# A decoder layer on one core: the four transposes of the expert input go ahead of the state products on TensorE

### What is the reference?

```python
x = _layernorm(x + mamba2(x))            # in-projection, 4-tap conv, silu, chunked state scan, gate, out-projection
x = _layernorm(x + cross_attention(x, ctx_1024))   # 16 heads of 8, 77 context rows
x = _layernorm(x + moe(x))               # below

# moe: 8 experts, the best 2 of each token
probs = jax.nn.softmax(xf @ router_w.T)
top_w, top_e = jax.lax.top_k(probs, 2)
top_w = top_w / sum(top_w)
c = sum(one_hot(top_e) * top_w[..., None], axis=1)
for e in range(8):
    h = jax.nn.silu(xf @ w1[e].T) * (xf @ v1[e].T)
    out = out + h @ w2[e] * c[:, e:e + 1]
```

### What was edited?

On TensorE, `columns(m)` moves from behind the state products to ahead of them and of the two waits in front of them. No other engine's program changes, and neither does the work. In row 0, which `front(0, None)` takes ahead of the loop, and in the last stage after the loop nothing changes.

```diff
                 if m is None:
                     b_by_tokens(b)
                     keep_busy(Y, 8)
+                if m is not None:
+                    columns(m)
+
                 reach(pe, "bw_r", b, 6)
                 reach(pe, "xtok_r", b, 2)
                 for h in range(NH):
...
                     mm.then_inc(done["upd"], 1)
                 if m is None:
                     keys()
-                else:
-                    columns(m)
                 reach(pe, "gz_r", b, NH)
```

### Where does the old version spend its time?

The page is one execution under the profiler, slowest core; times in us unless marked ns, Lnnn a source line. Parts: engine busy times, 40 slices in busy tenths (PEclk is TensorE's granted clock), DMA queues, the critical chain, the costliest instruction groups (busy, mean ns, idle before and its releaser), DMA issues.

```text
span 422.1 us, 6561 instructions
## 1 busy us (share of the span) xinstructions
PE 364.2 (86%) x2044; PEld 273.6 (65%) x2044; DVE 286.8 (68%) x678; ACT 199.8 (47%) x466; POOL 105.1 (25%) x125
## 2 busy tenths in 40 slices
PE   7798978987989999978989999869999998399981
PEld 5587753356877786456977775458777862288870
DVE  3866595688887842887879642988979424565552
ACT  4766215782136366772154567751362653114541
POOL 6130440125041122152041213160231121102232
PEclk9988789995899999985999999988999999559996
DMA  8800000000000000100000000100000000000000
GB/s 276 318 3 0 25 2 0 2 13 1 2 1 2 0 2 0 55 7 0 0 0 0 0 0 0 62 0 0 0 0 0 0 0 26 1 0 2 0 2 25
DMA packets 3882, 8.71 MB, mean 21 GB/s; under 512 B 716, under 2 KB 1433, under 8 KB 3481
## 3 DMA queue, kind: packets, MB, share of 16 engines
q1 hardware_dynamic: 3864, 8.49, 5.7%
HBM read 6.92 MB, written 1.05 MB: 19 GB/s over the span
## 4 chain that ended last, share of the span: by engine, by line
PE 44%; DVE 30%; issue 10%; ACT 7%; POOL 4%; DMA 1%; DVEq 1%; POOLq 0%; ACTq 0%; SPq 0%
PE moe_y L395 9%; PE moe L379 6%; PE moe L383 5%; PE moe L380 5%; DVE smax L1162 5%; DVE res L1034 3%; DVE acc L1039 3%; DVE rsum L1189 3%; PE front L484 2%; PE front L474 2%; DVE stage L1007 2%; POOL rstd L1344 2%; PE front L475 2%; DVE bst L1025 2%; DVE qst L1153 2%
## 5 line engine op out<-in xcount | busy, mean ns | idle before, releaser
L1322 POOL TENSOR_TENSOR res<-stage,res 128x512 f32<-128x512 f32 x32 | 41.0, 1280 | 136.8 <-ACT stage L714 136.8
L395 PEld LDWEIGHTS moe_y<-w2s,stage 128*128 128x128 f32 x512 | 65.4, 191 | 11.9 <-ACT stage L714 7.6
L1007 DVE SCALAR_TENSOR_TENSOR stage<-stage,moe 128x512 f32<-128x512 f32 x64 | 43.9, 686 | 42.6 <-ACT stage L720 42.6
L720 ACT ACTIVATE stage<-moe 128x512 f32<-128x512 f32 x64 | 38.6, 603 | 71.3 <-PE moe L383 69.5
L395 PE MATMUL moe_y<-w2s,stage 128*128 128x128 f32 x512 | 68.1, 277 | 2.0 <-ACT stage L714 1.9
L379 PE MATMUL moe<-x2H,w1H 128*128 128x512 f32 x128 | 58.0, 453 | 0.8 <-ACT x2H L735 0.7
L714 ACT ACTIVATE stage<-moe_y,lg 128x128 f32<-128x128 f32 x128 | 36.6, 369 | 42.4 <-PE moe_y L395 32.6
L380 PE MATMUL moe<-x2H,w1L 128*128 128x512 f32 x128 | 54.6, 426 | 0.0
L383 PE MATMUL moe<-x2L,w1H 128*128 128x512 f32 x128 | 54.1, 423 | 0.0
L1012 DVE TENSOR_TENSOR stage<-stage,moe 128x512 f32<-128x512 f32 x64 | 44.0, 687 | 9.2 <-DVE stage L1007 6.9
L757 ACT ACTIVATE pr<-front 77x512 f32<-77x512 f32 x64 | 34.6, 594 | 12.2 <-PE front L475 12.0
(11 more groups left out here) (208 smaller groups left out, 624.3 us busy)
## 6 DMA issues: line engine op xcount, KB each, us to landing
stage<-w SPq DMA_DIRECT2D x1, 1024.0 KB, 6.6
stage<-v SPq DMA_DIRECT2D x1, 1024.0 KB, 8.7
w2s<-w SPq DMA_DIRECT2D x1, 1024.0 KB, 10.7
xt<-x_tok SPq DMA_DIRECT2D x4, 256.0 KB, 3.0
out<-res SPq DMA_DIRECT2D x4, 256.0 KB, 2.5
xf<-x_feat SPq DMA_DIRECT2D x1, 768.0 KB, 6.1
pr<-xs SPq DMA_DIRECT2D x4, 128.0 KB, 2.2
gz<-w_in SPq DMA_DIRECT2D x1, 321.0 KB, 2.9
```

Of the source, the lines that this page charges most:

```text
L395: mm = pe.matmul(Y[:, t * D:(t + 1) * D], mt_h[:, u % 3, t * P:(t + 1) * P], w2s[:, u, :], start=(u % FC == 0 and t == 0), stop=(u % FC == ...
L720: act.activation(mt_u[:, u % 2, :], M[2 * u % 3][:, :], ACT.Tanh).then_inc(done["tanh_m"], 1)
L1007: dve.scalar_tensor_tensor(mt_u[:, u % 2, :], mt_u[:, u % 2, :], 1.0, a[:, :], ALU.add, ALU.mult).then_inc(done["moe_u"], 1)
L1322: pool.tensor_tensor(res[2][:, :, :], ye[:, e % 2, :].rearrange("p (t d) -> p t d", t=NT), res[1 if e == 0 else 2][:, :, :], ALU.add).then ...
```

### How long did it take before?

| | before |
|---|---|
| median of 3 runs | 423.87 us |
| profiled execution | 423.9 us |
| its span | 422.1 us |
| PE busy | 364.2 us (86%) |
| DVE busy | 286.8 us (68%) |
| ACT busy | 199.8 us (47%) |
| POOL busy | 105.1 us (25%) |
| mean granted TensorE clock | 0.915 |

### Faster or slower?

The edit cost 0.97% of the run time.

| | before | after |
|---|---|---|
| median of 16 runs each | 423.06 us | 426.76 us |
| lowest to highest | 420.69 to 424.26 us | 424.1 to 429.91 us |
| ratio of after to before, 95% interval | | 1.0097 [1.0067, 1.0127] |
| the profiled execution | 423.9 us | 429.7 us |
| its span | 422.1 us | 427.9 us |

The profiled execution of after lies near the top of its runs, and so does that of before (423.9 of 420.69 to 424.26); its 5.8 us over before are more than the 3.7 us of the medians.

The account below looks back on a forecast made before the run. TensorE works without a gap from the logits on, so late logits make a late pass: 1.1 + 1.1 + 0.5 = 2.7 us, plus about half a microsecond of clock, 3.2 us slower, 427.0 us, range 424.6 to 429.5 us.

Parts of the forecast that it names:

- The transposes cannot start sooner, and ScalarE's copy of them for the logits ends as before: Ahead of the logits: transposes already wait for VectorE's normalised rows, so the copy still ends at 193.11 in the second pass.
- The logits start 1.1 us later, since 2.82 us of products do not fit into a wait of 1.25 us: Behind the transposes at 1.2 GHz: products overlap the transposes' tail, take about 2.4 us more, to 194.4; logits 1.1 us later.
- This delay taken as nearly the whole cost of the change, with each pass at the clock that it had before: Over the three passes, late logits make late passes: 1.1 + 1.1 + 0.5 = 2.7 us of the 3.2 us forecast.
- 0.5 us for the third pass, whose clock had been back before its logits: Third pass: logits take 1.03 us and not 1.84, products at that clock fit better, so it may lose only 0.5 us.
- Half a microsecond for a clock that returns later after the emptier wait: TensorE behind the emptier stretch: the clock returns later, adding about half a microsecond to the 2.7 us.
- VectorE's scan of the state products later, but off the path: VectorE's state scan, which reads the products, slips by about the same as the logits and stays off the path.
- The way to the other side, a clock that comes back sooner behind the longer wait: Expert products: 2.4 GHz returns sooner, twelve in each of two passes give back 4.8 us, about 422.2 us; chance of faster 0.08.

### Why the forecast number was right and its reason mostly was not

The main cause of the measured 1.0% is TensorE's clock. The change empties the wait in which TensorE used to run the six state products while VectorE normalises; TensorE then idles 4.6 us in every pass, and more of the work behind that wait runs at 1.2 GHz. Three measurements show it ("unread" products are added TensorE work whose result nobody reads).

- With four of the six products left out of the changed kernel, the logits start as early as before (2.43 us after the normalisation's end) but the wait is as empty, and the kernel was still slower than before: 426.26 us against 421.86 us, ratio 1.0067 [1.0029, 1.0104]. The granted clock of its executions had a median of 0.918, against 0.934 in the kernel before; in 25 executions of the changed kernel itself the median was 0.920.
- With the changed order kept and the wait filled with six unread state products, the loss was gone: 420.59 us against 421.86 us.
- With the waits filled further, by unread products of 512 columns, the old order took 414.80 us and the changed order 414.76 us, against 422.80 us of the kernel before. Their stretches ran at 2.4 GHz throughout, and there the order costs nothing.

At 1.2 GHz the order does cost. Call the stretch of a pass the time from the start of VectorE's normalisation to the chunk products, which TensorE makes behind the first expert products. With the wait filled, the one pass that ran at 1.2 GHz had a stretch of 14.30 us; the old order's at 1.2 GHz is 13.42 us. So the loss has two parts: passes that are at 1.2 GHz more of the time, and late logits in passes that are at 1.2 GHz. In the two profiled executions the first and second passes, at 1.2 GHz already in the kernel before, lost 0.96 and 0.58 us, by logits 1.43 us later less what the clock gave back behind them. The third lost 2.59 us (11.32 to 13.91); an estimate from the old order's 13.42 us at 1.2 GHz gives 2.1 us of it to the clock and 0.5 us to the late logits. That is about half and half in this pair, whose kernel before had a granted clock as low as in any of its executions on record (0.915, median 0.934).

The steps of the prediction:

- **The transposes cannot start sooner, and ScalarE's copy of them for the logits ends as before: right, but for the third pass.** The transposes waited for VectorE before and after. In the second pass the copy ended 2.27 us after the normalisation before and 2.28 us in the changed kernel; in the third it was 1.82 and 2.28 us, as the transposes now ran at 1.2 GHz.
- **The logits start 1.1 us later, since 2.82 us of products do not fit into a wait of 1.25 us: right at 1.2 GHz, and too small.** They start 1.43 us later in passes one and two. The products were taken to end 2.4 us behind the transposes; the logits started 2.68 us behind them (197.51 - 194.83).
- **This delay taken as nearly the whole cost of the change, with each pass at the clock that it had before: the step that failed.** The moved products themselves had helped to hold the clock. At 2.4 GHz the same six products behind the transposes delayed the logits by 0.13 us and the chunk products by nothing. With only three of the six behind the transposes, the logits were 0.15 us later than in the old order at 1.2 GHz and the kernel was still slower (425.29 us against 421.86 us, ratio 1.0081 [1.0052, 1.0111]).
- **0.5 us for the third pass, whose clock had been back before its logits: the wrong size.** It became the largest loss, 2.59 us (a stretch of 11.32 us became 13.91), as its transposes and logits, at 2.4 GHz before, now ran at 1.2 GHz.
- **Half a microsecond for a clock that returns later after the emptier wait: the right mechanism, and too small.** The prediction worked it out from no row. The third pass of the profiled pair puts it at 2.1 us, by the estimate above. The kernel with four of six products left out puts it at 2.8 us by the ratio (0.67% of 422 us) and at 4.4 us by the medians, which is more than the whole change's 3.7 us. The intervals of the two ratios overlap (1.0067 and 1.0097), so how the loss of the medians divides between the clock and the late logits is not measured.
- **VectorE's scan of the state products later, but off the path: borne out.** Its second copy waited 0.70 us for the products, and the scan still ended at 198.93 us, 4.7 us ahead of the chunk products. With four products left out the scan was not late, and the kernel was slower all the same.
- **The way to the other side, a clock that comes back sooner behind the longer wait: it happened and was small.** From the logits to the chunk products passes one and two took 6.27 and 6.12 us against 6.73 and 6.96. That gave back 0.46 and 0.84 us, less than the 1.43 us lost just ahead; it was priced at 2.4 us a pass.

So it is luck that the forecast 427.0 us met 426.76 us. In the two profiled executions the passes one and two lost 1.54 us where the delay had been put at 2.2 us, and the third lost 2.59 us where it had been put at 0.5 us, with another 0.5 us for the clock; and the 3.2 us were added to 423.87 us, the median of three runs, where that of sixteen is 423.06 us.

On the clock gate the Trainium skill ("TensorE: Matmul & The Clock Gate", section "What's actually happening") says that throttled is the default state and that activity releases the throttle. The runs fit it: filling the waits raised the granted clock of the stretch from 0.50-0.70 to 1.00 in all six profiled passes. The same section of the Trainium skill says that the judging does not start anew with a kernel. No run here tests the start of a kernel, but in one execution identical instructions took 10.24 us in one pass and 14.30 us in another, so the clock of a pass is not set by its own instructions alone.

What stays open: one profiled execution of each kernel was read by stretches, and for the others only the time and the granted clock of the whole execution are known, not which passes kept 2.4 GHz. What the emptied wait does in a single pass is seen only where the clock fell inside it, as in all three passes of the changed kernel; with four products left out it did so in one of three passes. The changed kernel was timed beside a kernel before of 423.06 us, the experiments beside 421.86 and 422.80 us; each ratio is against its own.

### What carries over to other kernels?

Before moving TensorE work out of a wait, ask what the clock does in the work behind it: here the work that hid in a wait also helped to keep the clock up. Price a move at both clock levels, from rows at either, and test it with unread products in the waits of both orders: if the difference between the two goes away (here 414.80 and 414.76 us), it depended on the clock. And such filler can be worth more than the reordering: here it gave 8 us of 422.8. Where the clock varies from pass to pass, as here, compare the granted clock over many executions and not one profile with another: the two profiled ones had 0.915 and 0.916, the medians over 25 each were 0.934 and 0.920.

### What did the runs show of the hardware that was not expected?

- More TensorE work made the kernel faster. Six unread state products more a pass gave 418.93 us against 421.86 us; with eleven unread products of 512 columns a pass it was 414.80 us against 422.80 us. Without the latter the stretch from the normalisation's start to the chunk products took 11.32 to 13.42 us, with it 10.27 to 10.28 us.
- The clock can fall without a long idle gap. In the kernel before, it fell to 1.2 GHz in the second pass while no wait of TensorE between 185 and 189 us was longer than about 1.2 us (busy 0.66 of 2 us, then 1.50 of 2). It then stayed there until between 199 and 201 us, with TensorE busy 5.7 of the 8 us from 187 to 195 us and without a gap from there on:

```profile
185.00:187.00 2.00, 0.66 (x4) 0.42 (x4) 0.68 (x2) 1.77 (x9) 1.85 (x3) 0.92 0.00 0
187.00:189.00 2.00, 1.50 (x7) 1.50 (x8) 2.00 (x2) 0.45 (x2) 2.00 (x2) 0.50 0.00 0
```

- The code ahead of the change, the same in all eight kernels profiled, reached the first pass's normalisation at anything from 93.58 to 97.14 us. That alone explains 1.9 us of the 5.8 us between the two profiled executions, and warns against comparing two single profiles.
- The normalisation that everything here waits for takes 4.03 us for four instructions while GpSimd runs, and 1.11 us for four of the same form at 172.91 us of the kernel after, where GpSimd is idle but for the first 0.06 us. The Trainium skill ("SBUF — State Buffer", section "Who interferes with whom") says that VectorE and GpSimd share one pair of ports, that `tensor_scalar` can enter the modes that take it, and that one then blocks the other for an instruction; the trace fits that, but no run here took GpSimd's work away to show it.
